# VectorE's ranking and tile-table steps: in one row, or one step between each two text sums

## The chip, the cores and the metric

The kernel runs on one core of a Trainium2 chip. The metric is the device time of one execution in microseconds. Five engines work side by side, each through its own instructions in order: TensorE (PE, with its weight loads PEld), VectorE (DVE), ScalarE (ACT), GpSimd (POOL) and SyncE (SP), which here only issues DMA transfers. They wait for each other through semaphores.

## What is computed

A block of gated cross-attention followed by a mixture of experts, on 2 x 1024 tokens of width 256, in float32. Cut to what matters here:

```python
# part 1: additive attention of each token over 77 text positions
h   = tanh(txt_proj[:, None, :, :] + feat_proj[:, :, None, :] + b)   # 2 x 1024 x 77 x 256
rho = einsum('bftd,d->bft', h, w) + mask
att = softmax(rho)
x   = x + tanh(g_xattn) * (tanh(att@ctx@Wcw) * LN(x) + tanh(att@ctx@Wcb))
# part 2: 8 experts of hidden size 1024, the best 2 for each token
probs = softmax(LN(x) @ router_w.T); vals, idx = top_k(probs, 2)
for e in range(8):
    out += gate_e(vals, idx) * (gelu(LN(x) @ w1[e].T) @ w2[e].T)
return x + tanh(g_ffn) * out
```

## The kernel before

The 2048 tokens are worked off in four quarters of 512 (`NQ` = 4). In each quarter the tanh of part 1 is computed in 40 blocks (`NBLK`), each for one half of the 256 features and up to four text positions: feature column plus a text column, tanh, product with `w` into PSUM. Line numbers are those of the profile.

- *Text sums.* VectorE writes feature plus text column into `hbuf` (`sum_block`, line 1109), 512 wide, one instruction for each text position. ScalarE takes the tanh of all of a block's sums in one instruction (line 767). For some positions of a block (table `OWN`) ScalarE adds by its own bias instead (line 773): three of four in blocks 7 and 8 of quarters 1 to 3, one of four in blocks 9 to 13, none from 14 on. GpSimd makes one sum in each of blocks 1 to 6 (line 668). `hbuf` has eight slots, so VectorE can be at most eight blocks ahead of TensorE's products (line 876, semaphore `h_used`).
- *Settling a quarter.* While quarter q runs, quarter q-1 is finished: softmax, the affine step, the two best experts of each token, and `place`, which counts tokens per expert, writes each token's two row numbers (`slot`, line 1217) and the first free row of each expert (`pad_r`, line 1219). The table `DVE_S` says at which block VectorE takes which step; `place`, `ranks` and `table` stand at block 8.
- *ranks and table.* `ranks` (lines 1225 to 1242, 15 instructions) works out from the counts which tiles of 128 rows are whole and which expert each belongs to; `table` (lines 1266 to 1296, 16 instructions in quarters 0 to 2) writes for each tile its expert (`tab_e`), its first row (`tab_r`) and its gate mask, and what has been worked off. They handle 5, 6 and 8 tiles for quarters 0, 1 and 2. Both are generators: at each `yield from tie(...)` the last instruction raises a semaphore, control goes back to the caller, and when the generator is resumed VectorE first waits for that semaphore. There are ten ties in `ranks`, nine in `table`.
- *Rows to tiles.* GpSimd scatters the normalised rows to DRAM by `slot` (eight indirect DMAs, line 683). SP writes padding rows (line 494), waits for the table, the padding and the scatter (`settled`, lines 497 to 499), and then loads the rows of tiles (line 508) and the weights of their experts (line 518).
- *Tiles.* TensorE turns a tile's rows (line 899), VectorE copies them out (`x_out`, line 1303), TensorE multiplies with w1 in two halves (`up0`, `up1`, line 918), ScalarE takes the gelu (line 799), TensorE multiplies with w2 (`down0`, `down1`, line 930), VectorE applies the gate (`y_out`, line 1334), GpSimd adds the rows to the output by an indirect DMA (line 693). Tiles 0 to 18 are worked among the tanh blocks, at places written out by hand (`UP`, `XOUT`, `YOUT` and so on; block g = 40 q + k); the other 18 follow after the last quarter. VectorE's `x_out` for tile 4 stands at block 89, that for tile 9 at block 130; TensorE's `up0` for them stands at blocks 87 and 126.

In the last settling there are no text sums any more; there `ranks` (its own version, `last_ranks`, lines 1244 to 1263, also 15 instructions and ten ties) and `table` already run through `all_of`, which resumes a generator until it is done.

Of the kernel before, what the change touches and what calls it, by code (L numbers as in the profile page):

```python
# [143 lines left out]
def all_of(steps):  # L144


    for _ in steps:
        pass
# [19 lines left out]
def flamingo_moe(nc, x, ctxT, mask, columns, scalars, Ws, W, router, w1, w2, out):  # L168
    with ExitStack() as ctx:
# [270 lines left out]
        def summed(q, k):  # L440

            n = CG if k // DC < RS - 1 else T - CG * (RS - 1)
            return n, n - min(OWN[q][k], n - 1)

        def pooled(q, k):

            return BY_GPSIMD[q][k]
# [579 lines left out]
        def _(dve):  # L1027
# [18 lines left out]
            def constants():  # L1046
                dve.wait_ge(dve_const, 3)
                dve.wait_ge(mask_in, 16 * CG)
                for j in range(CG):
                    at = slice(32 * j, 32 * j + len(range(j, T, CG)))  # L1050
                    ins = v.tensor_scalar(mcol[at, :], mask_i[at, :], 1.0, NEG, ALU.subtract, ALU.mult)
                ins.then_inc(dve_const, 1)
                dve.wait_ge(pool_const, POOL_CONSTS)
                for k in range(2):
                    for c in range(DC):
                        ins = v.tensor_scalar(wrep[:, k, c, :], ones[:], cols[:, 2 + k, c:c + 1], None, ALU.mult)
                ins.then_inc(dve_const, 1)
                v.tensor_scalar(cum[:, 0, :], iota8[:], float(CAP), None, ALU.mult)
                v.tensor_scalar(worked[:], iota8[:], float(CAP), None, ALU.mult)
                v.memset(grain[:, 0:E], float(P))  # L1060

            def gate_projections():
                dve.wait_ge(setup_ps, DC + 2)
                for k in range(2):
                    v.tensor_copy(cwb[:, :, k, :], h_ps[:, k * B * TP:(k + 1) * B * TP]
                                  .rearrange("p (b t) -> p b t", b=B)).then_inc(setup_sb, 1)
# [36 lines left out]
            def sum_block(q, k, bb):  # L1103
                r, c = k // DC, k % DC
                if NBLK * q + k >= HB:
                    dve.wait_ge(h_used, NBLK * q + k + 1 - HB)
                mine = summed(q, k)[1] - pooled(q, k)
                for j in range(mine):
                    ins = v.tensor_scalar(hbuf[:, k % HB, j:j + 1, :], featT[:, c, q:q + 1, :],  # L1109
                                          txtb[:, c, bb, CG * r + j:CG * r + j + 1], None, ALU.add)  # L1110
                    if j == mine - 1:
                        ins.then_inc(sum_ok, 1)
                    if waiting and next(waiting[0], "done") == "done":
                        waiting.pop(0)

            link = Link(dve, s_link, 0)
            tie = Tie(dve, r_link)
            waiting = []

            def settle(step, q, bb):  # L1120
                def wide(a, n, axis=2):
# [176 lines left out]
            def x_out(i):  # L1298

                slot4 = i % 4  # L1300
                if i < TURNED:
                    dve.wait_ge(xsT_ps_ok, i + 1)
                    v.tensor_copy(xsT[:, i % 2].rearrange("p c k -> p (c k)"), xsT_ps).then_inc(xsT_ok, 1)  # L1303
                else:
                    dve.wait_ge(xs_in[slot4], landed(i))
                    dve.wait_ge(h_ps_ok, i - 1)
                    for b in range(0, P, SQ):
                        for d in range(0, P, SQ):
                            ins = v.transpose(xsT[d:d + SQ, i % 2, :, b:b + SQ],  # L1309
                                              xs[b:b + SQ, slot4, 0:D].rearrange("p (c k) -> p c k", c=DC)[:, :, d:d + SQ])  # L1310
                    ins.then_inc(xsT_ok, 1)
                if i >= 4:
                    dve.wait_ge(added, adds_to(i - 4))
                v.tensor_scalar(meta[:, slot4, 0:1].bitcast(I32), xs[:, slot4, D:D + 1], limit[:, 0:1], None, ALU.min)  # L1314
                if mixed(i):
                    m = MIX.index(i)
                    v.tensor_scalar(late_id[PIECE:P, m:m + 1], xs[PIECE:P, slot4, D:D + 1], limit[PIECE:P, 0:1], None, ALU.min)
                mine = tab_m[:, MIX.index(i), :] if mixed(i) else tab_o[:, entry(i), :]
                v.tensor_tensor(gates[:, i % 2], xs[:, slot4, D + 1:ROW], mine, ALU.mult).then_inc(meta_ok, 1)
                dve.wait_ge(meta_ok, 2 * i + 1)  # L1320
                v.tensor_reduce(meta[:, slot4, 1:2], gates[:, i % 2], AX.X, ALU.add).then_inc(meta_ok, 1)
# [7 lines left out]
            def y_out(i, slot4):  # L1329
                dve.wait_ge(y_ps_ok, i + 1)  # L1330
                dve.wait_ge(meta_ok, 2 * i + 2)
                if i >= 2:
                    dve.wait_ge(added, adds_to(i - 2))
                v.tensor_scalar(y_sb[:, slot4 % 2, :], y_ps, meta[:, slot4, 1:2], None, ALU.mult).then_inc(y_ok, 1)  # L1334

            def block_of(q, k):
                for name in DVE_S[q].get(k, ()):
                    if name in ("ranks", "table") and q < NQ:
                        waiting.append((ranks if name == "ranks" else table)(q - 1))
                    else:  # L1340
                        settle(name, q - 1, (q - 1) // 2)
                for name, i in DVE_TILE.get(NBLK * q + k, ()):
                    if name == "x":
                        x_out(i)
                    else:
                        y_out(i, i % 4)
                if q < NQ:
                    sum_block(q, k, q // 2)
                if q == 0:
                    if k == 0:  # L1350
                        prepare("projected1", 0)
                        dve.wait_ge(feat_sb_ok, DC)
                    if k == 1:
                        constants()
                    if k == GATES:
                        gate_projections()
                    if k in DVE_P:
                        prepare(DVE_P[k][1], DVE_P[k][0])
# [8 lines left out]
            for k in range(NBLK):  # L1367
                block_of(0, k)
            dve.wait_ge(feat_sb_ok, DC * NQ)
            for g in range(NBLK, END):  # L1370
                block_of(min(g // NBLK, NQ), g - NBLK * min(g // NBLK, NQ))
# [41 lines left out]
```

## Time and profile before

| | |
|---|---|
| median of 3 runs | 543.1 us (542.48 to 546.02) |
| the profiled execution | 539.94 us |
| its span, first to last instruction | 538.2 us |
| mean granted TensorE clock | 0.974 |
| PE busy | 483.3 us (90%) |
| DVE busy | 413.9 us (77%) |
| ACT busy | 347.3 us (65%) |
| POOL busy | 169.2 us (31%) |

The busy shares are means over two parts with different limits: the tanh part, up to about 340 us, in which ScalarE, VectorE and TensorE are all close to full, and the part after it, in which only tiles are worked. The chain that ended last follows the work back from the last instruction: at each step to what released it.

### The profile page before, as it was taken

The numbers are of one execution on the slowest core, as the hardware profiler recorded it, in microseconds if no ns is written. First come the engines' busy times: TensorE is split into PE (matmuls) and PEld (weight loads), VectorE is DVE, ScalarE is ACT, GpSimd is POOL, SyncE is SP. The second block draws the span as 40 slices with busy tenths as digits, with TensorE's granted clock in tenths as the row PEclk, the third lists the DMA queues.
The fourth block names the chain that finished last, engine by engine and source line by source line (L and its number), as shares of the span: only waits on it lengthen the run. The fifth ranks groups of instructions, "written<-read, shape, count | busy, mean of one in ns | idle before, by whom it ended". The sixth has DMA issues, their size and how long they took to land.

```text
span 538.2 us, 9878 instructions
## 1 busy us (share of the span) xinstructions
PE 483.3 (90%) x3280; PEld 297.3 (55%) x3280; DVE 413.9 (77%) x1419; ACT 347.3 (65%) x304; POOL 169.2 (31%) x119
## 2 busy tenths in 40 slices
PE   7897879668999988999989999999799999799992
PEld 5441223103444543555645556689799786676881
DVE  4999999899977899898798978476366663867620
ACT  1899999999999999999898998441011111011110
POOL 2000007160039371049353145046222212233232
PEclk9799999788999999999999999999999999999997
DMA  4104930046323047133376344736988979565512
GB/s 140 41 0 163 426 126 1 1 161 236 129 79 88 12 163 214 42 129 99 99 201 158 125 142 118 273 93 220 348 268 293 301 231 330 136 185 149 148 21 28
DMA packets 33081, 82.29 MB, mean 153 GB/s; under 512 B 4583, under 2 KB 25191, under 8 KB 26247
## 3 DMA queue, kind: packets, MB, share of 16 engines
q1 hardware_dynamic: 25200, 72.05, 37.6%
q0 software_dynamic: 7232, 9.59, 10.1%
q8 instruction: 27, 0.44, 0.3%
q14 instruction: 23, 0.19, 0.1%
q10 hardware_dynamic: 599, 0.02, 0.1%
HBM read 65.49 MB, written 16.16 MB: 152 GB/s over the span
## 4 chain that ended last, share of the span: by engine, by line
ACT 34%; DMA 27%; PE 21%; issue 7%; DVE 5%; POOL 5%; POOLq 0%; DVEq 0%; ACTq 0%
ACT hbuf L767 28%; DMA out<-y_sb,meta 22%; PE rho L876 8%; PE h_ps L918 6%; ACT hbuf L773 5%; DMA out<-y_sb,late_id 5%; PE y_bank L930 5%; POOL row_scratch L683 2%; POOL hbuf L668 1%; POOL out L693 1%; PE h_ps L821 1%; ACT hgT L799 1%; PE misc L856 1%; DVE rows L1172 1%; DVE hbuf L1109 1%
## 5 line engine op out<-in xcount | busy, mean ns | idle before, releaser
L767 ACT ACTIVATE hbuf<-hbuf 128x2048 f32<-128x2048 f32 (+3 forms) x160 | 248.6, 1612 | 14.8 <-DVE hbuf L1109 14.8
L1109 DVE TENSOR_SCALAR hbuf<-featT,txtb 128x512 f32<-128x512 f32 x514 | 221.5, 495 | 0.4
L876 PE MATMUL rho<-hbuf,wpad 128*32 128x512 f32 x1232 | 165.7, 623 | 26.0 <-ACT hbuf L773 15.2
L693 POOL DMA_INDIRECT out<-y_sb,meta x37 | 84.8, 2292 | 220.8 <-DVE y_sb L1334 103.8
L930 PE MATMUL y_bank<-w_sb,hgT 128*128 x528 | 124.3, 384 | 4.2 <-DVE y_sb L1334 4.1
L918 PEld LDWEIGHTS h_ps<-xsT,w_st 128*128 128x128 f32 x960 | 110.8, 192 | 29.3 <-issue 22.2
L918 PE MATMUL h_ps<-xsT,w_st 128*128 128x128 f32 x960 | 117.1, 278 | 5.1 <-DVE xsT L1303 2.4
L930 PEld LDWEIGHTS y_bank<-w_sb,hgT 128*128 128x128 f32 x528 | 96.6, 190 | 34.4 <-issue 23.2
L799 ACT ACTIVATE hgT<-h_ps 128x1024 f32<-128x1024 f32 x33 | 33.6, 1018 | 117.7 <-PE h_ps L918 117.7
L876 PEld LDWEIGHTS rho<-hbuf,wpad 128*32 128x32 f32 x1232 | 30.3, 110 | 113.9 <-ACT hbuf L767 40.5
L1309 DVE STREAM_TRANSPOSE xsT<-xs 32x64 f32<-32x64 f32 x272 | 64.1, 236 | 3.5
L773 ACT ACTIVATE hbuf<-featT,txtb 128x512 f32<-128x512 f32 x84 | 56.3, 708 | 0.0
L683 POOL DMA_INDIRECT row_scratch<-rows,slot x32 | 34.9, 1091 | 32.3 <-DVE slot L1217 23.7
L1334 DVE TENSOR_SCALAR y_sb<-y_bank,meta 128x256 f32<-128x256 f32 x37 | 17.8, 482 | 35.0 <-PE y_bank L930 31.8
L668 POOL TENSOR_SCALAR hbuf<-featT,txtb 128x512 f32<-128x512 f32 x18 | 32.7, 2254 | 17.5 <-PE rho L876 17.5
L1314 DVE TENSOR_SCALAR meta<-xs,limit 128x1 int32<-128x1 f32 x37 | 7.7, 208 | 30.4 <-DMA out<-y_sb,late_id 15.7
L1303 DVE COPY xsT<-xsT_bank 128x256 f32<-128x256 f32 x20 | 8.4, 418 | 19.2 <-PE xsT_bank L899 19.2
L657 POOL TENSOR_TENSOR rstd<-var,negh 128x4 f32<-128x4 f32 x4 | 4.6, 1161 | 57.6 <-DVE var L1081 57.6
L795 ACT ACTIVATE featT<-h_ps 128x1024 f32<-128x1024 f32 x4 | 4.1, 1023 | 24.1 <-PE h_ps L944 24.1
L961 PE MATMUL y_bank<-w_sb,hgT 128*64 x64 | 14.7, 382 | 3.4 <-DVE hgT L1326 3.4
L856 PE MATMUL misc<-hgT,W_sb 128*128 128x512 f32 x32 | 15.6, 614 | 0.8 <-DVE hgT L1097 0.8
L963 PE MATMUL y_bank<-hbuf,hgT 128*64 128x256 f32 x64 | 14.7, 382 | 0.0
(171 smaller groups left out, 293.6 us busy)
## 6 DMA issues: line engine op xcount, KB each, us to landing
w_st<-in_w SPq DMA_DIRECT2D x30, 1024.0 KB, 5.0
hbuf<-in_w SPq DMA_DIRECT2D x15, 1024.0 KB, 7.8
w_sb<-in_w SPq DMA_DIRECT2D x8, 1024.0 KB, 13.1
row_scratch<-pad SPq DMA_DIRECT2D x33, 132.5 KB, 2.8
xs<-row_scratch SPq DMA_DIRECT2D x33, 132.5 KB, 4.9
x_res<-in_x SPq DMA_DIRECT2D x4, 512.0 KB, 5.8
out<-x_res SPq DMA_DIRECT2D x4, 512.0 KB, 5.0
hgT<-in_x SPq DMA_DIRECT2D x3, 512.0 KB, 3.7
```

The lines of the kernel that those rows point to most:

```text
L668: g.tensor_scalar(hbuf[:, k % HB, j, :], featT[:, c, q, :], txtb[:, c, q // 2, CG * r + j:CG * r + j + 1], None, ALU.add).then_inc(pool_su ...
L683: g.indirect_dma_start(out=scratch, out_offset=bass.IndirectOffsetOnAxis(ap=slot[:, k, t:t + 1], axis=0), in_=rows[:, t, :], in_offset=Non ...
L693: g.indirect_dma_start(out=out, out_offset=bass.IndirectOffsetOnAxis(ap=meta[at, slot4, 0:1].bitcast(I32), axis=0), in_=y_sb[at, slot4 % 2 ...
L767: ins = s.activation(h, h, ACT.Tanh)
L773: ins = s.activation(hbuf[:, k % HB, j, :], featT[:, c, q, :], ACT.Tanh, bias=txtb[:, c, bb, CG * r + j:CG * r + j + 1])
L799: s.activation(hgT[:, par].rearrange("p c k -> p (c k)"), h_ps[:], ACT.Gelu).then_inc(hg_ok, 1)
L856: ins = t.matmul(misc[e][:], W_sb[:, c, e * P:(e + 1) * P], xnT[:, c, :], start=(c == 0), stop=(c == DC - 1))
L876: ins = t.matmul(rho[q % 2][32 * j:32 * j + 32, :], wpad[:, c, 31 - r:63 - r], hbuf[:, k % HB, j, :], start=(k == 0), stop=(last and c == ...
L918: ins = t.matmul(h_ps[:, at], w1_at(i)[:, c, at], xsT[:, i % 2, c, :], start=(c == 0), stop=(c == DC - 1))
L930: ins = t.matmul(y_ps, hgT[:, i % 2, c, :], w2_sb[:, bass.ds(experts[i], 1), c, :], start=(c == 0), stop=(c == HC - 1))
L1109: ins = v.tensor_scalar(hbuf[:, k % HB, j:j + 1, :], featT[:, c, q:q + 1, :], txtb[:, c, bb, CG * r + j:CG * r + j + 1], None, ALU.add)
L1309: ins = v.transpose(xsT[d:d + SQ, i % 2, :, b:b + SQ], xs[b:b + SQ, slot4, 0:D].rearrange("p (c k) -> p c k", c=DC)[:, :, d:d + SQ])
```

## The change

In quarters 1 to 3, `ranks` and `table` no longer go into the list `waiting`, from which `sum_block` took one step after each text sum; `block_of` runs each of them to its end at once, at block 8, behind `place` and ahead of that block's sums. The instructions, their waits and their order among themselves are the same.

```diff
@@ sum_block
                     if j == mine - 1:
                         ins.then_inc(sum_ok, 1)
-                    if waiting and next(waiting[0], "done") == "done":
-                        waiting.pop(0)
 
             link = Link(dve, s_link, 0)
             tie = Tie(dve, r_link)
-            waiting = []
@@ block_of
                 for name in DVE_S[q].get(k, ()):
                     if name in ("ranks", "table") and q < NQ:
-                        waiting.append((ranks if name == "ranks" else table)(q - 1))
+                        all_of((ranks if name == "ranks" else table)(q - 1))
                     else:
                         settle(name, q - 1, (q - 1) // 2)
```

## Rows read from the trace of the kernel before

**Rows 1.** The page: granted TensorE clock in 40 equal slices, in tenths.
```profile
PEclk9799999788999999999999999999999999999997
```

**Rows 2.** The page: shares of the chain that ended last, by engine.
```profile
ACT 34%; DMA 27%; PE 21%; issue 7%; DVE 5%; POOL 5%; POOLq 0%; DVEq 0%; ACTq 0%
```

**Rows 3.** Busy time by stretch: length, PE, PEld, DVE, ACT, POOL, clock, DMA.
```profile
126.00:155.00 29.00, 26.43 (x205) 13.31 (x197) 25.99 (x74) 28.97 (x18) 0.00 (x0) 1.00 0.39 141
...
202.00:245.00 43.00, 40.29 (x294) 19.63 (x294) 41.00 (x110) 43.00 (x26) 10.72 (x3) 1.00 0.38 121
...
290.00:340.00 50.00, 50.00 (x373) 28.46 (x373) 41.48 (x112) 47.32 (x30) 16.36 (x4) 1.00 0.45 134
```

**Rows 4.** VectorE's timeline in quarter 1: start, us, line, output<-inputs.
```profile
107.28 0.48 DVE L1109 TENSOR_SCALAR hbuf<-featT,txtb 128x512 f32<-128x512 f32 x1
107.68 0.16 DVE L1227 TENSOR_TENSOR left<-cum,worked 128x8 f32<-128x8 f32 x1
107.75 0.48 DVE L1109 TENSOR_SCALAR hbuf<-featT,txtb 128x512 f32<-128x512 f32 x1
...
113.64 0.23 DVE L1271 TENSOR_TENSOR owns<-first,iotan 128x80 f32<-128x80 f32 x1
113.79 0.23 DVE L1272 TENSOR_TENSOR owns<-end,iotan 128x80 f32<-128x80 f32 x1
...
115.85 0.31 DVE L1287 TENSOR_REDUCE tabf<-what 128x10 f32<-128x160 f32 x1
...
116.58 0.16 DVE L1289 CAST tab_e<-tabf 128x5 int32<-128x5 f32 x1
...
118.86 8.00 DVE L1109 TENSOR_SCALAR hbuf<-featT,txtb 128x512 f32<-128x512 f32 x20
```

**Rows 5.** VectorE's timeline in the last settling, ranks and what follows it.
```profile
360.96 0.16 DVE L1246 TENSOR_TENSOR left<-cum,worked 128x8 f32<-128x8 f32 x1
361.15 0.17 DVE L1247 TENSOR_SCALAR full_i<-left 128x8 int32<-128x8 f32 x1
361.35 0.17 DVE L1249 TENSOR_SCALAR full<-full_i 128x8 f32<-128x8 int32 x1
361.56 0.17 DVE L1250 SCALAR_TENSOR_TENSOR grain<-full,left 128x8 f32<-128x8 f32 x1
361.65 0.22 DVE L1251 TENSOR_TENSOR_SCAN end<-ones,full 128x8 f32<-128x8 f32 x1
...
363.64 0.48 DVE L1334 TENSOR_SCALAR y_sb<-y_bank,meta 128x256 f32<-128x256 f32 x1
```

**Rows 6.** ScalarE's timeline at block 8 of quarters 1 and 2.
```profile
107.80 0.63 ACT L767 ACTIVATE hbuf<-hbuf 128x512 f32<-128x512 f32 x1 [0.61 <-DVE hbuf L1109]
...
190.16 0.62 ACT L767 ACTIVATE hbuf<-hbuf 128x512 f32<-128x512 f32 x1
```

**Rows 7.** VectorE's timeline in quarters 2 and 3.
```profile
188.02 0.48 DVE L1109 TENSOR_SCALAR hbuf<-featT,txtb 128x512 f32<-128x512 f32 x1
...
272.31 0.48 DVE L1109 TENSOR_SCALAR hbuf<-featT,txtb 128x512 f32<-128x512 f32 x1
...
274.50 0.40 DVE L1303 COPY xsT<-xsT_bank 128x256 f32<-128x256 f32 x1
...
280.01 0.28 DVE L1271 TENSOR_TENSOR owns<-first,iotan 128x128 f32<-128x128 f32 x1
```

**Rows 8.** TensorE's timeline late in quarter 1 and in quarter 3.
```profile
155.00 1.07 PE L876 MATMUL rho<-hbuf,wpad 128*32 128x512 f32 x8 [0.73 <-ACT hbuf L767]
...
274.96 2.05 PE L918 MATMUL h_ps<-xsT,w_st 128*128 128x128 f32 x16 [1.91 <-DVE xsT L1303]
```

**Rows 9.** Waits of SP's queue: us in total, times, longest us.
```profile
SPq L499 <- DMA row_scratch<-rows,slot: 11.1, 4, 6.2
```

**Rows 10.** Busy time by half microseconds in quarter 1, columns as in rows 3.
```profile
102.50:103.00 0.50, 0.08 (x1) 0.08 (x1) 0.47 (x4) 0.40 (x2) 0.00 (x0) 0.50 0.00 0
103.00:103.50 0.50, 0.50 (x3) 0.50 (x3) 0.50 (x3) 0.50 (x2) 0.00 (x0) 0.50 0.00 0
106.50:107.00 0.50, 0.50 (x8) 0.00 (x0) 0.43 (x5) 0.50 (x2) 0.00 (x0) 0.52 0.00 0
```

## The prediction

> **What bounds the kernel now.** I read the busy lines of the page first, then the chain that ended last, then the stretches in which quarters 1 to 3 compute tanh, then the timelines of VectorE, ScalarE and TensorE around block 8 of each of these quarters. The chain runs over ScalarE for a third of the span, over add-DMAs for a quarter, over TensorE for a fifth, and over VectorE for 5% only [rows 2]. But what counts is the place that the change touches. From the middle of quarter 0's settling on, three stretches show who sets the pace: in quarter 1 ScalarE is busy 28.97 of 29 us, in quarter 2 43.00 of 43, and in quarter 3 TensorE 50.00 of 50 [rows 3]. An engine without idle time cannot make up a delay. So the question for each quarter is whether the row of VectorE steps holds up ScalarE (quarters 1, 2) or TensorE (quarter 3), and by how much.
>
> At block 8 VectorE has just finished `place`, and it is late: in quarter 1 ScalarE sits idle 0.61 us for VectorE's first text sum of that block and starts 0.04 us after it ends (107.28 + 0.48, then 107.80) [rows 4, 6]. In quarter 3 TensorE sits idle 1.91 us until VectorE has copied the turned rows of tile 9 [rows 8]. There is no lead at this place behind which work could be hidden.
>
> **What the change does to the steps.** Nothing is removed or added: `ranks` has 15 instructions, 10 of them ended by a wait for themselves (a tie), `table` for quarters 0 to 2 has 16, 9 of them tied. Before, a sum stands behind each tie (sum at 107.28, step at 107.68, sum at 107.75), so that a tied step takes 0.07 us of VectorE [rows 4]; the 20 sums and all steps take 107.28 to 118.86, 11.58 us, which is about 8.0 us of sums (0.40 each, start to start) and 3.6 of steps. After, all 31 instructions stand ahead of block 8's first sum.
>
> **Length of the row.** The last quarter runs its `ranks` in one row already, also 15 instructions and 10 ties: from 360.96 to 363.64, 2.68 us. In it a tied step takes 0.19 to 0.20 us from start to start (360.96 to 361.15, 361.15 to 361.35), an untied one 0.09 (361.56 to 361.65) [rows 5]. That row holds one long cast that the earlier quarters lack (0.2 us) and lacks two wider steps (0.05 each), so I take 2.55. `table` with 5 tiles: three wide untied steps at 0.15 (113.64 to 113.79), three wide tied at 0.23 + 0.04, the 40-wide one at an estimated 0.12 (between narrow and wide), the reduction at 0.31 + 0.04, three narrow untied at 0.09, five narrow tied at 0.20 [rows 4, 5]: 0.45 + 0.81 + 0.12 + 0.35 + 0.27 + 1.00 = 3.00. So 5.55 us in quarter 1. With 6 tiles about 0.1 more, 5.65. With 8 tiles the wide steps take 0.28 instead of 0.23 [rows 7], six times 0.05 and 0.1 for the reduction, 5.95. The floor: a tie costs nothing beyond its instruction, 0.04 less for 19 ties, 0.8 less per row. The ceiling: all 12 untied steps cost as much as tied ones, 0.11 more each, 1.3 more per row.
>
> **Quarter 1.** Block 8's first sum starts 5.55 us later. ScalarE was already waiting for it [rows 6], so it is 5.55 later as well. From there to 155 us it has no idle time [rows 3], and TensorE at 155.00 again waits for it, 0.73 us [rows 8]. Nothing takes the delay back. Queued behind the row on VectorE are only text sums; three sums a block (1.2 us) are faster than ScalarE's 2.0 us a block, so the delay doesn't grow: **+5.55**.
>
> **Quarter 2.** Here ScalarE has a gelu and a table load in between and begins block 8 at 190.16, while the sum that starts at 188.02 could have released it at 188.54 [rows 6, 7]. This cover of 1.62 us comes off: 5.65 - 1.62 = **+4.03**. The turned rows of tile 4 stand behind the same row and reach TensorE at about the time at which ScalarE resumes. ScalarE is then without idle time to 245 [rows 3].
>
> **Quarter 3.** Between `place` (272.31) and the copy for tile 9 (274.50) lay four sums and three small steps, 2.19 us [rows 7]. After, the row and four sums: 5.95 + 1.60. The copy comes 5.95 - 0.59 = 5.36 us later. TensorE, which already waits 1.91 us for it [rows 8], is in order: its rho products queue behind this `up0`, and it has no idle time to 340 [rows 3]: **+5.36**. ScalarE's own delay there (its block 8 comes about 4.8 later) is the smaller one and is covered.
>
> **TensorE's clock.** TensorE now stands 1.91 + 5.36 = 7.3 us in quarter 3. In quarter 1 there is such a pause: from 102.5 to 103.0 TensorE works 0.08 of 0.5 us and the granted clock is at the lower of its two levels (1.2 instead of 2.4 GHz); from 103.0 it is busy, and the clock comes back only at 107.0 [rows 10]. Four microseconds at half speed are 2 us of work lost. I expect the same once in quarter 3, where TensorE sets the pace: **+2.0**. Bounds: nothing, if the clock stays up; 4, if it stays low as long as in the second slice of the page (0.7 over 13.45 us, so about 8 us low) [rows 1]. In quarters 1 and 2 TensorE has idle time behind the stall (2.6 of 29 us, 2.7 of 43) [rows 3], and I count nothing.
>
> **What the earlier table brings.** `tab_e` of quarter 0 is written at 116.58 [rows 4]; in the row it comes some 4.7 us earlier. SP waits for it, but its next wait, for the scattered rows, ends last in all four quarters (11.1 us in total) [rows 9]. The scatter starts from `slot`, which `place` has written ahead of all this; pads, scatter and row loads therefore keep their times: 0.
>
> **Sum.** 5.55 + 4.03 + 5.36 + 2.0 = 16.9 us. The profiled execution has a span of 538.2 us and a time of 539.94, so it would become 556.8; the median of the runs is 543.1, 3.2 above it, so I predict **560.0 us**. With the floor and ceiling of the rows (-2.4 and +4.0) and of the clock (-2 and +2) the sum is 12.5 to 22.9, 555.6 to 566.0.
>
> **A rule weighed against these rows.** The last quarter's row shows a tied step at 0.19 us and an untied one at 0.09 [rows 5]. The Trainium skill, VectorE: DVE Perf Modes, section Rules for kernel authors, advises for chained operations to minimise their count and not the semaphores, since those cost nothing extra. By that rule the row would take no more VectorE time than the scattered steps do, 3.6 us in quarter 1. The stalls would be 3.6, 2.1 (3.7 - 1.62) and 3.4 (4.0 - 0.59) and, with 2.0 for the clock, the time 554.2. The trace disagrees for instructions of this size, so it gets a small chance.
>
> **Rivals.** (a) *No stall*: ScalarE and TensorE make the delay up, because VectorE does not bind and eight text-sum buffers lie between. For it: VectorE is on the chain for 5% only [rows 2]. Against it: the lead is gone at block 8, as the two waits show [rows 6, 8]. Result 543 us, no change. (b) *Earlier loads win*: if the table, not the scatter, were the last of SP's waits, rows and weights would be requested 4.7 us earlier in three quarters, at most 14 us; it decides only if those loads are on the path and the stalls are covered. Against it: SP's order of waits [rows 9]. It would give 529 at best, faster. (c) *Part of it is absorbed*: quarter 1's delay vanishes if TensorE, not ScalarE, were behind at 155. Against it: the wait of 0.73 there [rows 8]. Result 554.4. (d) *The cheap row* of the rule: 554.2. (e) *More than this*: the clock stays low for long in quarters 1 and 2 as well and uses up TensorE's idle time, 2 us more in each, 564 or above.
>
> **How the numbers follow.** My forecast, three stalls that add up: 0.78. (a) 0.05, (b) 0.02, (c) 0.06, (d) 0.03, (e) 0.06. The range from 554.5 to 564.5 leaves out (a), (b), the upper part of (e) and the corners in which all bounds fall to one side. One per cent, 5.4 us, is about what a measurement here can tell from no change. Slower by more than that: forecast, (c), (d) and (e), 0.93; within it 0.05; faster 0.02.
>
> **What would show it.** Right: after `place` 31 small VectorE instructions without a sum, 5.5 to 6.0 us long; ScalarE idle for 6.2, 4.0 and some 5 us ahead of block 8; TensorE waiting 7.3 us for tile 9's rows in quarter 3 with the clock at the low level behind it; SP's first row load of quarter 1 still at about 121.7 us. Wrong: a row of under 5 us, ScalarE's wait shrinking again before the quarter ends, SP requesting rows earlier, or an unchanged distance from the last tanh to the end that hides a shift.

## The result and the profile after

| | before | after |
|---|---|---|
| median | 543.3 us (542.48 to 546.02, 4 runs) | 577.12 us (573.05 to 579.85, 4 runs) |
| the profiled execution | 539.94 us | 573.05 us |
| its span | 538.2 us | 571.3 us |
| mean granted TensorE clock | 0.974 | 0.932 |

The ratio is 1.0607, with a 95% interval from 1.0568 to 1.0647: slower, by twice what was forecast (33.8 us instead of 16.9). The direction was right; the size was not.

**Where the time went.** Once a quarter GpSimd works out `rstd` in the settling of the quarter before. Each time it waits for VectorE at the same place of the work, ahead of `place`, so the distance from one `rstd` to the next is the length of a quarter. The timeline of GpSimd before, these lines alone (start, us, line; idle time before it in brackets):

```profile
99.39 1.04 POOL L673 TENSOR_TENSOR rstd<-var,negh 128x4 f32<-128x4 f32 x1 [4.13 <-DVE var L1158]
...
180.13 1.04 POOL L673 TENSOR_TENSOR rstd<-var,negh 128x4 f32<-128x4 f32 x1 [1.35 <-DVE var L1158]
...
264.42 1.04 POOL L673 TENSOR_TENSOR rstd<-var,negh 128x4 f32<-128x4 f32 x1 [1.49 <-DVE var L1158]
...
351.44 1.04 POOL L673 TENSOR_TENSOR rstd<-var,negh 128x4 f32<-128x4 f32 x1 [17.76 <-DVE var L1158]
```

The same after, with the scatter's eight instructions of quarter 1 and the last one of quarter 2 (from here on, line numbers of the later part are 3 lower than before: `slot` 1214, `x_out` 1300):

```profile
99.97 1.04 POOL L673 TENSOR_TENSOR rstd<-var,negh 128x4 f32<-128x4 f32 x1 [4.16 <-DVE var L1155]
108.64 1.15 POOL L683 DMA_INDIRECT row_scratch<-rows,slot  x1 [7.63 <-DVE slot L1214]
110.08 0.99 POOL L683 DMA_INDIRECT row_scratch<-rows,slot  x1 [0.30 <-issue]
111.38 0.99 POOL L683 DMA_INDIRECT row_scratch<-rows,slot  x1 [0.30 <-issue]
112.67 0.96 POOL L683 DMA_INDIRECT row_scratch<-rows,slot  x1 [0.30 <-issue]
113.94 1.29 POOL L683 DMA_INDIRECT row_scratch<-rows,slot  x1 [0.30 <-issue]
115.54 1.28 POOL L683 DMA_INDIRECT row_scratch<-rows,slot  x1 [0.30 <-issue]
117.12 12.37 POOL L683 DMA_INDIRECT row_scratch<-rows,slot  x1 [0.31 <-issue]
129.79 0.96 POOL L683 DMA_INDIRECT row_scratch<-rows,slot  x1 [0.30 <-issue]
...
191.92 1.04 POOL L673 TENSOR_TENSOR rstd<-var,negh 128x4 f32<-128x4 f32 x1 [1.04 <-DVE var L1155]
...
210.49 13.95 POOL L683 DMA_INDIRECT row_scratch<-rows,slot  x1 [0.30 <-issue]
...
288.45 1.04 POOL L673 TENSOR_TENSOR rstd<-var,negh 128x4 f32<-128x4 f32 x1 [1.49 <-DVE var L1155]
...
383.49 1.04 POOL L673 TENSOR_TENSOR rstd<-var,negh 128x4 f32<-128x4 f32 x1 [17.73 <-DVE var L1155]
```

Before, the quarters take 80.74, 84.29 and 87.02 us; after, 91.95, 96.53 and 95.04: 11.21, 12.24 and 8.02 longer. With 0.58 us ahead of the first `rstd` and 1.05 behind the last these make the 33.1 us of the span. The forecast had 5.55, 4.03 and 7.36 (5.36 and the clock's 2.0). Quarter 3 is about as foretold; quarters 1 and 2 each lose a second time.

**The first loss is the one foretold.** VectorE's timeline after, the two ends of the row in quarter 1, and in quarter 2 the train of sums:

```profile
107.79 0.17 DVE L1216 CAST pad_r<-cum 128x8 int32<-128x8 f32 x1
107.87 0.16 DVE L1224 TENSOR_TENSOR left<-cum,worked 128x8 f32<-128x8 f32 x1
108.06 0.17 DVE L1225 TENSOR_SCALAR full_i<-left 128x8 int32<-128x8 f32 x1
...
113.24 0.17 DVE L1293 TENSOR_TENSOR worked<-worked,taken 128x8 f32<-128x8 f32 x1
113.44 15.93 DVE L1109 TENSOR_SCALAR hbuf<-featT,txtb 128x512 f32<-128x512 f32 x40
...
209.58 14.73 DVE L1109 TENSOR_SCALAR hbuf<-featT,txtb 128x512 f32<-128x512 f32 x37
```

The row takes from 107.87 to 113.44, 5.57 us. ScalarE, after, waits for the sum behind it in quarters 1, 2 and 3, where before it waited 0.61 us in quarter 1 [rows 6]:

```profile
113.96 0.63 ACT L767 ACTIVATE hbuf<-hbuf 128x512 f32<-128x512 f32 x1 [6.20 <-DVE hbuf L1109]
...
206.21 0.63 ACT L767 ACTIVATE hbuf<-hbuf 128x512 f32<-128x512 f32 x1 [4.15 <-DVE hbuf L1109]
...
303.00 0.63 ACT L767 ACTIVATE hbuf<-hbuf 128x512 f32<-128x512 f32 x1 [4.89 <-DVE hbuf L1109]
```

**The second loss was not foretold.** In quarter 1 the seventh scatter instruction takes 12.37 us, in quarter 2 the eighth 13.95, where none took more than 1.51 in quarter 1 before. VectorE's train of 40 sums ends at 113.44 + 15.93 = 129.37, the held instruction at 117.12 + 12.37 = 129.49; the train of 37 ends at 209.58 + 14.73 = 224.31, the held instruction at 224.44. Both end 0.12 to 0.13 us after the last sum. These two scatter instructions did not finish as long as VectorE ran sums without anything between them; that the sums held them is tested in the experiments. Not every instruction beside the train was held: the two that began at 113.94 and 115.54 took 1.29 and 1.28 us. Before, the small steps stood between these sums up to 118.86 [rows 4], and the last scatter instruction of quarter 1 ended at 118.99.

All that waits for the scatter moves. SP's queue after, its first row load of quarter 1 (before, it came at 121.74), then its waits for the scattered rows (before, 11.1 us in total [rows 9]):

```profile
133.51 0.37 SPq L508 DMA_DIRECT2D xs<-row_scratch  x1
```

```profile
SPq L499 <- DMA row_scratch<-rows,slot: 34.6, 4, 16.6
```

TensorE's timeline after (idle time in brackets) shows both losses: it waits for the late rows in quarters 1 and 2, and for the copied rows behind the row of steps in quarter 3, 7.52 us instead of 1.91 [rows 8]:

```profile
135.67 0.69 PE L899 MATMUL xsT_bank<-ident,xs 128*128 128x128 f32 x2 [4.58 <-DMA xs<-row_scratch]
...
229.53 0.69 PE L899 MATMUL xsT_bank<-ident,xs 128*128 128x128 f32 x2 [7.99 <-DMA xs<-row_scratch]
...
304.60 3.79 PE L918 MATMUL h_ps<-xsT,w_st 128*128 128x128 f32 x16 [7.52 <-DVE xsT L1300]
```

TensorE works in order, so the products behind line 899 wait too. VectorE is in order as well: behind the trains stand tile steps that need TensorE, the copy of the turned rows in quarter 1 and the gate of a tile in quarter 2. So VectorE stands still for 7.02 and 11.89 us, with the next sums behind these steps, and ScalarE runs out of sums:

```profile
136.40 0.42 DVE L1300 COPY xsT<-xsT_bank 128x256 f32<-128x256 f32 x1 [7.02 <-PE xsT_bank L899]
...
236.21 0.48 DVE L1331 TENSOR_SCALAR y_sb<-y_bank,meta 128x256 f32<-128x256 f32 x1 [11.89 <-PE y_bank L930]
```

Busy time after, by stretches that answer to those of [rows 3] moved by 11.8, 24 and 32 us:

```profile
137.80:166.80 29.00, 27.31 (x202) 15.14 (x198) 23.57 (x66) 24.09 (x15) 0.00 (x0) 0.92 0.38 139
226.00:269.00 43.00, 39.47 (x270) 20.04 (x274) 31.75 (x86) 35.66 (x21) 10.27 (x3) 0.90 0.38 121
322.00:372.00 50.00, 50.00 (x374) 28.55 (x373) 41.30 (x112) 47.11 (x30) 15.58 (x3) 1.00 0.38 109
```

ScalarE, which never stood still in the first two of these stretches before, is idle for 4.9 and 7.3 us in them; quarter 3's stretch is as it was. TensorE's granted clock falls with its waits: from 135.5 to 140.0 and from 229.5 to 234.0 us it is 0.50 (1.2 GHz), and over the two stretches 0.92 and 0.90, where before it was 1.00 [rows 3]. How much of the second loss is the wait and how much the clock behind it is not separated here.

**The sign of it stood in the trace before.** Two lines of it, GpSimd and VectorE in quarter 1:

```profile
156.75 10.12 POOL L693 DMA_INDIRECT out<-y_sb,meta  x1 [37.77 <-DVE y_sb L1334]
```

```profile
155.80 9.59 DVE L1109 TENSOR_SCALAR hbuf<-featT,txtb 128x512 f32<-128x512 f32 x24
```

An indirect add of GpSimd takes 10.12 us while VectorE runs 24 sums without a break, to 165.39; it ends at 166.87, 1.48 us later, which is about the length of an add that is not held. Three more adds of quarters 2 and 3 take 9.00, 8.60 and 5.43 us (235.87, 306.81, 323.61), each beside such a train and ending 1.43 or 1.44 us behind it. Other adds take 1.6 us (255.24) or 1.9 (261.06). It cost nothing that the trace shows: no engine's idle time there is put down to that add.

### The profile page after: what moved, and what is told of

It is laid out like the page before. It is cut to its first block, busy times and chain, and to the rows that moved or that the text cites. A ratio compares the mean times of both kernels' runs of the same rounds, so it can differ in the third digit from the quotient of the medians.

```text
span 571.3 us, 9881 instructions
## 1 busy us (share of the span) xinstructions
PE 495.4 (87%) x3280; PEld 305.8 (54%) x3280; DVE 418.9 (73%) x1419; ACT 348.2 (61%) x304; POOL 193.4 (34%) x119
## 4 chain that ended last, share of the span: by engine, by line
PE 38%; DMA 20%; ACT 17%; POOL 9%; DVE 7%; issue 6%; SPq 0%; POOLq 0%; DVEq 0%; ACTq 0%
ACT hbuf L767 14%; DMA out<-y_sb,meta 14%; PE h_ps L918 12%; PE rho L876 11%; PE y_bank L930 10%; POOL row_scratch L683 5%; DMA row_scratch<-rows,slot 3%; ACT hbuf L773 3%; PE y_bank L961 2%; POOL hbuf L668 2%; PE h_ps L944 1%; POOL out L693 1%; DMA out<-y_sb,late_id 1%; DMA hgT<-in_x 1%; DMA w_st<-in_w 1%
## 5 line engine op out<-in xcount | busy, mean ns | idle before, releaser
L1109 DVE TENSOR_SCALAR hbuf<-featT,txtb 128x512 f32<-128x512 f32 x514 | 217.1, 495 | 0.5
L876 PE MATMUL rho<-hbuf,wpad 128*32 128x512 f32 x1232 | 169.2, 638 | 26.5 <-ACT hbuf L773 17.6
L918 PEld LDWEIGHTS h_ps<-xsT,w_st 128*128 128x128 f32 x960 | 115.6, 199 | 40.0 <-issue 23.1
L918 PE MATMUL h_ps<-xsT,w_st 128*128 128x128 f32 x960 | 122.1, 286 | 15.0 <-DVE xsT L1300 13.9
L876 PEld LDWEIGHTS rho<-hbuf,wpad 128*32 128x32 f32 x1232 | 31.6, 112 | 114.5 <-ACT hbuf L773 40.5
L683 POOL DMA_INDIRECT row_scratch<-rows,slot x32 | 58.2, 1819 | 32.3 <-DVE slot L1214 23.8
L899 PE MATMUL xsT_bank<-ident,xs 128*128 128x128 f32 x40 | 8.7, 302 | 13.2 <-DMA xs<-row_scratch 12.6
L961 PE MATMUL y_bank<-w_sb,hgT 128*64 x64 | 16.2, 411 | 3.4 <-DVE hgT L1323 3.4
L899 PEld LDWEIGHTS xsT_bank<-ident,xs 128*128 128x128 f32 x40 | 4.7, 148 | 22.1 <-DMA xs<-row_scratch 14.4
```

The source lines that it names most:

```text
L683: g.indirect_dma_start(out=scratch, out_offset=bass.IndirectOffsetOnAxis(ap=slot[:, k, t:t + 1], axis=0), in_=rows[:, t, :], in_offset=Non ...
L876: ins = t.matmul(rho[q % 2][32 * j:32 * j + 32, :], wpad[:, c, 31 - r:63 - r], hbuf[:, k % HB, j, :], start=(k == 0), stop=(last and c == ...
L918: ins = t.matmul(h_ps[:, at], w1_at(i)[:, c, at], xsT[:, i % 2, c, :], start=(c == 0), stop=(c == DC - 1))
L961: t.matmul(y_ps[0:PIECE, :], hgT[:, i % 2, c, 0:PIECE], w2_sb[:, bass.ds(experts[i], 1), c, :], start=(c == 0), stop=(c == HC - 1), skip_g ...
```

## The experiments

Two theories of the second loss were on trial. *Held by the train:* sums back to back hold GpSimd's scatter, and anything that breaks the train frees it. *The row itself:* the 31 steps in one row cost more behind them than the sum says, whatever becomes of the scatter. The length of each quarter by `rstd`, against before, is the measure of a single execution, in us. It leaves out what lies behind the last `rstd`: there the profiled executions took 1.05 to 5.74 us more than that of the kernel before, whose 539.94 us is below every other run of that kernel (540.7 and up). Whole executions are therefore compared by their medians.

| | quarter 1 | quarter 2 | quarter 3 | scatter held |
|---|---|---|---|---|
| forecast | +5.55 | +4.03 | +7.36 | no |
| after | +11.21 | +12.24 | +8.02 | quarters 1, 2 |
| a small instruction behind each sum | +5.57 | +4.26 | +7.81 | no |
| one behind each block's sums | +5.61 | +4.28 | +8.56 | no |
| sums of two tensors | +5.79 | +4.69 | +8.38 | no |
| row in quarter 1 alone | +5.57 | +0.01 | 0.00 | no |
| row in quarter 3 alone | +0.01 | +0.01 | +7.05 | no |
| no row, two steps behind each sum | +10.49 | +1.34 | +2.61 | quarter 1 |
| tile 9's copy two blocks earlier | +0.01 | +0.02 | -1.99 | no |

**1. A small instruction behind each sum.** The changed kernel; behind each text sum of blocks 8 to 15 of quarters 1 to 3 VectorE runs a 128x8 addition that nobody uses.

```diff
+                    if q and 8 <= k < 16:
+                        v.tensor_tensor(spare[:, spared.pop(), :], iota8[:], iota8[:], ALU.add)
```

> The changed kernel with one more small VectorE instruction (a 128x8 sum into a spare tile) behind each text sum of blocks 8 to 15 of quarters 1 to 3. The row stays as it is. Theory A: GpSimd's indirect DMA of the scatter cannot go on while text sums follow each other without a break (one took 12.37 us in quarter 1 and one 13.95 in quarter 2), and a small instruction in between lets it in. Then every scatter instruction takes 1 to 1.7 us, SP requests quarter 1's first rows near 122 us instead of 133.5, the 13 us behind it vanish, and what is left are the three stalls (5.6 + 4.3 + 5.6) and 1.7 for the clock: about 561 us, 558 to 564. Theory B: the whole loss comes from the row and its stalls, and the late scatter has another cause: 575 to 580, with a scatter instruction of 12 us as before.

Measured: 561.11 us (560.92 to 562.79), ratio 1.0322 [1.028, 1.0365]. Adding work to VectorE took 16.0 us off the changed kernel. The expectation of the held scatter (558 to 564) came true. In VectorE's timeline of this run the small instruction costs 0.08 us between two sums:

```profile
113.55 0.49 DVE L1112 TENSOR_SCALAR hbuf<-featT,txtb 128x512 f32<-128x512 f32 x1
113.95 0.16 DVE L1117 TENSOR_TENSOR spare<-iota 128x8 f32<-128x8 f32 x1
114.03 0.48 DVE L1112 TENSOR_SCALAR hbuf<-featT,txtb 128x512 f32<-128x512 f32 x1
```

No scatter instruction of quarter 1 takes over 1.22 us, and SP loads its first rows at 122.17. The quarters are 5.57, 4.26 and 7.81 longer: the forecast's terms. ScalarE is again busy 28.97 of 29 and 43.00 of 43 us in the stretches that answer to [rows 3] (132 to 161 and 212 to 255), with the clock at 1.00. So the second loss, 13.83 us over the three quarters (31.47 less 17.64), hangs on what stands between the sums, not on the row. (The two spans, 571.3 and 559.4, differ by 11.9 us only: behind the last `rstd` this run took 1.8 us more.)

**2. Two steps behind each sum, no row.** The kernel before, with `waiting` emptied twice as fast: no stall of 5.6 us, but a longer train behind it.

```diff
-                    if waiting and next(waiting[0], "done") == "done":
-                        waiting.pop(0)
+                    for _ in range(2):
+                        if waiting and next(waiting[0], "done") == "done":
+                            waiting.pop(0)
```

> The kernel before, with two steps of ranks and table behind each text sum instead of one: no row ahead of block 8, but the steps are used up after 11 sums instead of 21, so that a train of text sums without breaks begins some 3 us earlier, while GpSimd still has part of the scatter to do. Theory A: the last one to three scatter instructions of quarters 1 and 2 wait until VectorE next pauses; SP requests quarter 1's first rows near 131 us instead of 121.7; the time becomes 556 to 566 without any row. Theory B: nothing waits for a row, so 543 to 545.

Measured: 554.39 us (550.98 to 558.19), ratio 1.0169 [1.011, 1.0228]: far above what the row theory allows, and a little below the range of the other. Its profiled execution, VectorE, then GpSimd:

```profile
116.07 11.96 DVE L1109 TENSOR_SCALAR hbuf<-featT,txtb 128x512 f32<-128x512 f32 x30
```

```profile
118.56 9.60 POOL L683 DMA_INDIRECT row_scratch<-rows,slot  x1 [0.30 <-issue]
```

The train ends at 128.03, the eighth scatter instruction at 128.16, again 0.13 us later. Quarter 1 is 10.49 us longer without any row. In quarter 2 the scatter passed, which is why the time falls short of the range. A held scatter needs no row. (The 2.61 us of quarter 3 are a TensorE wait of 2.97 us for tile 9's rows instead of 1.91, as more steps stand ahead of their copy, and slower work behind it at a granted clock of 0.50 from 289.5 to 292.5: 16 products at 2.54 us instead of 2.05, eight rho products at 1.94 instead of 1.07, eight of line 930 at 2.21 instead of 1.99.)

**3. The row in quarter 3 alone.**

```diff
-                        waiting.append((ranks if name == "ranks" else table)(q - 1))
+                        steps = (ranks if name == "ranks" else table)(q - 1)
+                        if q == 3:
+                            all_of(steps)
+                        else:
+                            waiting.append(steps)
```

> The row in quarter 3 only; quarters 1 and 2 take one step behind each sum as before. Theory A: in quarter 3 VectorE pauses for a tile before the scatter is done, so the scatter is not held; what counts is the stall of 5.6 us at tile 9's rows and 1.7 us at the lower clock: 550 to 552. Theory B, all three rows cost alike: a third of 33.8, that is 554.5.

Measured: 550.91 us (550.77 to 552.63), ratio 1.0125 [1.0087, 1.0163], 7.4 above the kernel before beside it (543.54). TensorE waits for tile 9's rows and then works at the low clock (0.50 to 283.5 us), so that 16 products take 3.50 us instead of 2.05 [rows 8]:

```profile
280.48 3.50 PE L918 MATMUL h_ps<-xsT,w_st 128*128 128x128 f32 x16 [7.53 <-DVE xsT L1303]
```

This is the forecast's stall and clock term for quarter 3, alone, at 7.05 us in the trace. The other expectation, a third of 33.8 us (554.5), is out.

**4. The row in quarter 1 alone** (`q == 1` in the same edit).

> The row in quarter 1 only. Theory A: ScalarE's stall of 5.6 us and, behind it, another 5.6 us because the held scatter makes the first tile's rows and weights late: 554 to 556, with SP's first row request near 133.5 us. Theory B (the row's stall alone): 549.

Measured: 550.92 us (548.54, 550.70, 551.14, 555.52), ratio 1.0154 [1.0096, 1.0212]: between the two expectations. The profiled execution is the fastest of the four. In it VectorE's train and GpSimd's last scatter instruction are

```profile
113.26 15.93 DVE L1109 TENSOR_SCALAR hbuf<-featT,txtb 128x512 f32<-128x512 f32 x40
```

```profile
118.53 1.28 POOL L683 DMA_INDIRECT row_scratch<-rows,slot  x1 [0.30 <-issue]
```

The same train of 40 sums in 15.93 us as after, and four scatter instructions pass through it at 1.28 or 1.29 us each. The quarter is 5.57 longer, the row and nothing else. No scatter instruction of this execution was held. So the train makes a hold possible, not certain. Whether the three other runs were held isn't known, since only this one was profiled.

**5. Sums of two tensors.** The changed kernel, where the sums of blocks 8 to 13 are made by another operation on VectorE, also back to back.

```diff
-                    ins = v.tensor_scalar(hbuf[:, k % HB, j:j + 1, :], featT[:, c, q:q + 1, :],
-                                          txtb[:, c, bb, CG * r + j:CG * r + j + 1], None, ALU.add)
+                    if q and 8 <= k < 14:
+                        ins = v.tensor_tensor(hbuf[:, k % HB, j, :], featT[:, c, q, :],
+                                              txtb[:, c, bb, CG * r + j:CG * r + j + 1].to_broadcast([P, QT]), ALU.add)
...
```

> The changed kernel, with the text sums of blocks 8 to 13 of quarters 1 to 3 written as a sum of two tensors (the text column repeated 512 times) instead of a tensor plus a scalar. The train has no breaks, and it is slower: the 128x320 sum of two tensors took 0.48 us, so I estimate 0.65 for 512 columns, three in a block 1.95 us against ScalarE's 1.98. Theory A1, the hold belongs to the kind of instruction (512 columns in 0.48 us, faster than a sum of two tensors could do them): every scatter instruction takes 1 to 1.7 us and the time is 560 to 565, close to the run with small instructions between the sums. Theory A2, any train without breaks holds GpSimd: a scatter instruction of 10 us or more in quarters 1 and 2, 573 to 580. The Trainium skill, SBUF - State Buffer, section Who interferes with whom, says that a sum of two tensors has no mode that takes both ports and lets descriptors be written, while a tensor plus a scalar can take both; by that, A1.

Measured: 561.23 us (560.29 to 561.93), ratio 1.0323 [1.028, 1.0366]. VectorE's train in quarter 1:

```profile
112.91 9.89 DVE L1110 TENSOR_TENSOR hbuf<-featT,txtb 128x512 f32<-128x512 f32 x16
```

It has no break either, and each sum takes half as long again (9.89 / 16 = 0.62 us). Yet the scatter instructions that run beside it take 0.96 to 1.02 us, and in the other two quarters at most 1.50. Slower sums made the kernel 15.9 us faster than the change left it. So a full VectorE alone does not hold the scatter. These sums differ from the others in form and in pace, and which of the two frees the scatter is not separated by this run.

For the adds it is not so simple. In quarter 2 of the same execution, GpSimd, then VectorE:

```profile
205.95 6.11 POOL L693 DMA_INDIRECT out<-y_sb,meta  x1 [0.30 <-issue]
```

```profile
205.07 5.51 DVE L1110 TENSOR_TENSOR hbuf<-featT,txtb 128x512 f32<-128x512 f32 x9
```

The add ends at 212.06, 1.48 us behind the last of nine sums of two tensors, just as the held adds before ended behind theirs; another add, at 294.38, began beside twelve such sums and took 2.16 us. So sums of two tensors freed the scatter, but are no safeguard for every indirect DMA.

The Trainium skill, SBUF — State Buffer, section Who interferes with whom, says that operations such as `tensor_scalar` can run in a form that takes the ports which VectorE shares with GpSimd and shuts GpSimd out, and that `tensor_tensor` has no such form but, with both inputs in SBUF, contends with what GpSimd reads. For the scatter this pair of runs agrees with the first half (12.37 us beside the one, at most 1.50 beside the other). The add of 6.11 us is in line with the second half; that it comes from there is not shown.

**6. One small instruction a block.** As 1, but behind the last sum of each block only, so that it comes every 1.3 us.

```diff
+                    if q and 8 <= k < 16 and j == mine - 1:
```

> The changed kernel with one small VectorE instruction behind the last text sum of each of the blocks 8 to 15, eight in a quarter instead of one behind each of 24 sums. If one break is enough for one scatter instruction: instructions of at most 2.5 us (the next break is 1.2 to 1.6 us away), quarter 1's first rows requested by 124 us, 561 to 563. If a scatter instruction needs several breaks: 3 to 5 us each for those behind the row, quarter 1's rows requested at 126 to 130 us, 564 to 572. If breaks have nothing to do with it: 575 to 580.

Measured: 560.8 us (558.14 to 562.97), ratio 1.0295 [1.0248, 1.0341]. One break every three sums is enough; the scatter instructions in its stretch of quarter 1 take 0.97 us each, and none of the three quarters' takes more than 1.77:

```profile
114.22 1.27 DVE L1112 TENSOR_SCALAR hbuf<-featT,txtb 128x512 f32<-128x512 f32 x3
115.41 0.16 DVE L1117 TENSOR_TENSOR spare<-iota 128x8 f32<-128x8 f32 x1
115.49 1.28 DVE L1112 TENSOR_SCALAR hbuf<-featT,txtb 128x512 f32<-128x512 f32 x3
```

**7. Tile 9's copy two blocks earlier, in the kernel before.** If TensorE's 1.91 us of idle time in quarter 3 [rows 8] is a real loss, the copy ahead of block 8's sums gives it back.

```diff
-        XOUT = (60, 68, 72, 84, 89, 104, 108, 119, 123, 130, 134, 141, 149, 155, 160, 160, 162, 169,
+        XOUT = (60, 68, 72, 84, 89, 104, 108, 119, 123, 128, 134, 141, 149, 155, 160, 160, 162, 169,
```

> The kernel before, with VectorE's copy of tile 9's turned rows moved from block 130 to block 128, behind place and ahead of that block's text sum. TensorE waited 1.91 us for that copy in quarter 3 and had no idle time from there to 340 us, by the same argument by which I costed the row's stall there. If the argument holds, the wait goes to about 0.1 us and the time falls by 1.5 to 2: 541.5 to 542 where the kernel before takes 543.5. Rival: block 8's first text sum, 0.75 us later, holds ScalarE and takes it back: 543 to 544.5.

Measured: 541.69 us (539.6 to 543.7, 12 runs) against 544.29 (17 runs), ratio 0.9959 [0.9935, 0.9984]. TensorE's timeline has no idle time at that place any more, and quarter 3 is 1.99 us shorter:

```profile
272.81 1.06 PE L876 MATMUL rho<-hbuf,wpad 128*32 128x512 f32 x8
273.81 2.05 PE L918 MATMUL h_ps<-xsT,w_st 128*128 128x128 f32 x16
```

By its median this is the fastest of all versions. The step is small, 0.4% with an interval of 0.2 to 0.7, so below the 2% from which a version is called faster here; it fits 1.99 us gained at this place, without pinning it down. The profiled execution itself (543.49 us) lost more behind the last `rstd` (4.75 us) than it gained here.

## Why the prediction was wrong in size

- **The length of the row: right.** 5.55 was worked out for quarter 1, 5.57 measured; 5.65 against 5.86 (199.83 to 205.69) in quarter 2, 5.95 against 6.12 (296.35 to 302.47) in quarter 3. Tied steps take 0.19 to 0.21 us, as in the last settling [rows 5].
- **Quarter 1, +5.55: right as far as it went.** Alone, with nothing held, the row makes the quarter 5.57 longer (experiment 4). No part of it is made up, so rivals (a) and (c) fall.
- **Quarter 2, +4.03: right.** 4.26 in experiment 1; the cover of the gelu came off as foreseen.
- **Quarter 3, +5.36, and the clock, +2.0: right together.** TensorE's wait grew by 7.52 - 1.91 = 5.61. The 16 products behind it took 3.79 instead of 2.05, with a granted clock of 0.50 from 304.5 to 309.5, where before they ran at 1.00, and the eight rho products behind them 1.76 instead of 1.07: 1.74 + 0.69 = 2.43 us at 1.2 instead of 2.4 GHz, where 2.0 were foretold. In experiment 3 the clock cost 1.45. Alone the two came to 7.05 (experiment 3) and beside the other rows to 7.81 (experiment 1), against 7.36.
- **"What the earlier table brings ... pads, scatter and row loads therefore keep their times: 0": wrong.** This is the step that failed. `slot` was written in time and the scatter started in time (108.64 after, 108.05 before), but it didn't end in time: its end depends on what VectorE runs meanwhile. SP's first row load, named as a sign at about 121.7 us, came at 133.51. The step looked at who must have written what, and not at what the moved steps had done for GpSimd by standing between the sums; the term was put at 0, and held adds stood in the trace before. In the profiled execution it cost 5.64 us in quarter 1 (11.21 less 5.57), 7.98 in quarter 2 (12.24 less 4.26) and nothing of note in quarter 3, where the scatter wasn't held.
- **"Queued behind the row on VectorE are only text sums": true, and not harmless.** Their being only text sums is what shut GpSimd out.
- **The sum.** With the scatter free, three kernels, each with a small change of its own to the sums, took 561.11, 561.23 and 560.8 us: the forecast's 560.0 is close to the time of the change without the hold. The median after is about 16 us above these.
- **The rivals.** (b) is out: rows came later, not earlier, and with the scatter free too they were not requested earlier (122.17 in experiment 1, 121.74 before). (d), the cheap row at 3.6 us, is out by the 5.57 measured. What the Trainium skill, VectorE: DVE Perf Modes, says of chained operations (section Rules for kernel authors: minimise their count, not the semaphores) doesn't hold for instructions this small (0.21 us from start to start with a wait, 108.06 to 108.27, and 0.09 without, 108.47 to 108.56, in the same row). (e) named the clock as what would take the time past 564. The clock did fall in quarters 1 and 2, but behind the waits for the held scatter; with the scatter free it stayed at 1.00 in the stretches of [rows 3] and the time below 564. No rival had the hold.

What is open: why some trains hold the scatter and others, like that of experiment 4, let it pass; and why an add was held beside sums of two tensors. Also not shown is how much of the span of 7 us between the runs after comes from it, as the kernel before spread over 6 us itself (540.7 to 546.76 in 17 runs).

## What to carry to other kernels

When small VectorE steps are moved out of a row of large ones, ask what else ran in the gaps that they made: here GpSimd's scatter got done in them. A scatter whose inputs are ready is not thereby done; look in the trace for long instructions of the same kind beside long trains, even where they cost nothing, and keep a small instruction between large `tensor_scalar` sums while a DMA of GpSimd is awaited; here a 128x8 addition every three sums was enough. A delay at a place where the engine that sets the pace already waits came through in full here (by the quarter's length 5.57 us in experiment 4, and in experiment 3 7.05 with the clock's 1.45), and 1.91 us of waiting taken away made its quarter 1.99 us shorter (experiment 7).

## What the runs showed of the hardware that was not expected

A single indirect DMA instruction of GpSimd, which takes about 1 us, took 9.60, 12.37 and 13.95 us beside back-to-back 128x512 `tensor_scalar` sums on VectorE, and ended 0.12 to 0.13 us after the last of them. Such a hold is not certain: with the same train of 40 sums, one execution held an instruction and another let four pass at 1.28 or 1.29 us. The Trainium skill, SBUF — State Buffer, section A bandwidth-pool intuition that's wrong (but worth ruling out), has a blocked instruction go on about 115 ns behind the end of VectorE's; the trace agrees with 0.12 to 0.13 us for the scatter, but here behind the end of a whole train of up to 40 instructions; the held adds ended 1.43 to 1.48 us behind theirs. One 128x8 addition every three sums, 0.08 us of VectorE's time, was enough to keep it at 0.97 us.
